# Layer 0 of a CIN tower two blocks ahead, and a partial contraction tile padded to 128 rows

### What does this kernel compute?

```python
# e: (512, 39, 32), embedding rows gathered from 39 tables
hidden = e
for i in range(3):                                  # W0 (39*39, 200), W1 and W2 (39*100, 200)
    z = einsum('bmd,bnd->bmnd', e, hidden).reshape(B, -1, D)
    cur = relu(einsum('bcd,co->bod', z, W[i]) + b[i][None, :, None])
    hidden, direct = (cur[:, :100], cur[:, 100:]) if i < 2 else (cur, cur)
    finals.append(direct)
z = concatenate(finals, axis=1).sum(-1)             # (512, 400)
h = concatenate([z, dense_ctx], axis=1)
h = relu(h @ W_top1 + b_top1)
h = relu(h @ W_top2 + b_top2)
y = h @ W_top3
```

### Which lines change?

Layer 0 (B) runs two blocks ahead of A in place of one: the first iteration is -2, and iteration i holds B of block i+2. The first two B phases are evacuated in the iteration that follows, right behind the next B phase's granules, and the second of them (iteration -1) accumulates in the two PSUM banks of C, which C first needs in iteration 1. The transposes and stores of x for the first 128 batch rows, and the gathers of the second, move later. The last tile of A and C is processed with all 128 rows instead of 61: its rows from 61 on are ones times ones, from buffers that are set to ones at the start, and the packed weight tile already holds zeros there.

```diff
@@ -20,6 +20,7 @@
 TG = 3
 QB, QA = 3, G + 1
 OFFSETS = QB + 2 * QA
+AHEAD = 2
 KTOP = HALF + DENSE // 4
 SLOTS = 6
 PAIRS = G // 2
@@ -55,11 +56,11 @@
 
 
 def exists(kind, i):
-    return {"A": 0 <= i <= BLOCKS - 1, "B": -1 <= i <= BLOCKS - 2, "C": 1 <= i <= BLOCKS}[kind]
+    return {"A": 0 <= i <= BLOCKS - 1, "B": -AHEAD <= i < BLOCKS - AHEAD, "C": 1 <= i <= BLOCKS}[kind]
 
 
 def block_of(kind, i):
-    return i + {"A": 0, "B": 1, "C": -1}[kind]
+    return i + {"A": 0, "B": AHEAD, "C": -1}[kind]
 
 
 def granule_tiles(kind, q):
@@ -71,21 +72,32 @@
 def turn_at(c, n):
 
     if c == 0:
-        return [(-2, 0), (-1, 4), (-1, 16), (0, 4)][n]
+        return [(-3, 0), (0, 4), (0, 14), (1, 4)][n]
     return PER_CHUNK * c - 4 + n // 2, 4 + 12 * (n % 2)
 
 
 def fetch_at(c, f):
 
     if c == 1:
-        return 1 + f // 4, (4, 10, 16, 22)[f % 4]
+        return 2 + f // 4, (4, 10, 16, 22)[f % 4]
     return PER_CHUNK * (c - 1) - 2 + f // 3, (4, 12, 20)[f % 3]
 
 
+def evac_at(table, kind, i):
+
+    if kind == "B" and i < 0:
+        return i + 1, QB
+    return i + (kind == "C"), table[kind]
+
+
+def acc_of(kind, i):
+    return "C" if (kind, i) == ("B", -1) else kind
+
+
 def build_counts():
 
     z, low_pool, low_dve, hidden, pair, spread, phase = {}, {}, {}, {}, {}, {}, {}
-    for i in range(-1, BLOCKS + 2):
+    for i in range(-AHEAD, BLOCKS + 2):
         for o in range(OFFSETS):
             kind, q = kind_at(o)
             if not exists(kind, i):
@@ -224,7 +236,7 @@
         def rows_of(kind, q):
             if kind == "B":
                 return K0 + 1
-            return P if q < G else EX + 1
+            return P
 
         def tiles_of(kind, q):
 
@@ -233,7 +245,7 @@
                          K0LAST if t == T0 - 1 else K0) for t in range(TG * q, min(T0, TG * q + TG))]
             base = T0 + (LT if kind == "C" else 0)
             if q == G:
-                return [(0, base + J * G, EX + 1, EX)]
+                return [(0, base + J * G, P, P)]
             return [(u, base + J * q + u, P, P) for u in range(J)]
 
         def before(o):
@@ -326,6 +338,10 @@
                 for pb, dst in enumerate(store_hidden_rows(hidden_dram[kind], block_of(kind, i))):
                     sp.dma_start(dst, hidden_t[32 * pb:32 * pb + 32, :, :, :]).then_inc(hidden_stored, 16)
 
+            def made(source, block):
+
+                return block - {"B": AHEAD, "A": 0}[source]
+
             def load_pair(kind, i, p):
 
                 if not exists(kind, i):
@@ -334,7 +350,7 @@
                 at = block_of(kind, i)
                 if p == 0:
 
-                    sp.wait_ge(hidden_stored, 16 * H_STORES * HIDDEN[source, i - 1])
+                    sp.wait_ge(hidden_stored, 16 * H_STORES * HIDDEN[source, made(source, at)])
                 k = PAIR[kind, i, p]
                 if k >= HR_SLOTS:
 
...
@@ -367,33 +383,37 @@
                              ).then_inc(hx_loaded, 16)
 
             store_x(0)
-            load_shifted(-1)
+            load_shifted(-AHEAD)
             sp.wait_ge(w_high, 1 + W_CHUNKS)
             sp.wait_ge(w_low, 1 + W_CHUNKS)
-            for i in range(-1, BLOCKS + 1):
+            for i in range(-AHEAD, BLOCKS + 1):
                 load_shifted(i + 1)
                 repeat_x("A", i + 1)
                 load_pair("A", i, 4)
+                if evac_at(POOL_AT, "B", i - 1) == (i, QB):
+                    store_hidden("B", i - 1)
                 load_pair("C", i, 0)
                 if (i, 4) in TURNS:
                     store_x(TURNS[i, 4])
                 for p in (1, 2, 3):
                     load_pair("C", i, p)
-                store_hidden("B", i)
+                if evac_at(POOL_AT, "B", i) == (i, POOL_AT["B"]):
+                    store_hidden("B", i)
                 load_extra("C", i)
                 repeat_x("C", i + 1)
                 load_pair("C", i, 4)
                 load_pair("A", i + 1, 0)
-                if (i, 16) in TURNS:
-                    store_x(TURNS[i, 16])
+                for o in (14, 16):
+                    if (i, o) in TURNS:
+                        store_x(TURNS[i, o])
                 for p in (1, 2, 3):
                     load_pair("A", i + 1, p)
                 store_hidden("A", i)
                 load_extra("A", i + 1)
-                if i == BLOCKS - 2:
+                if i == BLOCKS - AHEAD:
                     sp.wait_ge(x_turned, CHUNKS * SUBS)
                     sp.wait_ge(x_stored, 16 * X_STORES * CHUNKS * SUBS)
-                    sp.wait_ge(z_done, Z["B", BLOCKS - 2, QB - 1])
+                    sp.wait_ge(z_done, Z["B", BLOCKS - AHEAD - 1, QB - 1])
                     for dst, src in ((w1t, w_top1), (b1t, b_top1), (w2t, w_top2), (b2t, b_top2), (w3t, w_top3)):
                         sp.dma_start(dst, src).then_inc(top_loaded, 16)
 
...
@@ -508,17 +528,17 @@
                 if HIDDEN[kind, i] > 1:
 
                     act.wait_ge(hidden_turned, HIDDEN[kind, i] - 1)
-                act.activation(taken[:, :, 0:HALF], acc[kind][:, :, 0:HALF], ACT.Relu).then_inc(hidden_taken, 1)
+                act.activation(taken[:, :, 0:HALF], acc[acc_of(kind, i)][:, :, 0:HALF], ACT.Relu).then_inc(hidden_taken, 1)
 
             act.wait_ge(ones_ready, 1)
-            for i in range(-2, BLOCKS + 2):
+            for i in range(-AHEAD - 1, BLOCKS + 2):
                 for o in range(OFFSETS):
-                    for kind, di in (("C", -1), ("B", 0), ("A", 0)):
-                        if o == LOW_AT[kind]:
-                            copy_low(kind, i + di)
-                    for kind in "BA":
-                        if o == TAKE_AT[kind]:
-                            take_hidden(kind, i)
+                    for kind, j in (("C", i - 1), ("B", i - 1), ("B", i), ("A", i)):
+                        if evac_at(LOW_AT, kind, j) == (i, o):
+                            copy_low(kind, j)
+                    for kind, j in (("B", i - 1), ("B", i), ("A", i)):
+                        if evac_at(TAKE_AT, kind, j) == (i, o):
+                            take_hidden(kind, j)
                     if o == QB - 1:
                         spread_x("A", i, 0)
                     if o == QB + G - 1:
@@ -615,8 +635,7 @@
                 if q == G:
                     dve.wait_ge(hx_loaded, 16 * (2 * i + 1 - (i > 0) + (kind == "C" and exists("A", i))
                                                  if i < BLOCKS else 2 * BLOCKS))
-                    dve.tensor_tensor(zf[0:EX + 1, s, 0, :], xps[0:EX + 1, J, :], hx[0:EX + 1, :], ALU.mult
-                                      ).then_inc(z_done, 1)
+                    dve.tensor_tensor(zf[:, s, 0, :], xps[:, J, :], hx[:, :], ALU.mult).then_inc(z_done, 1)
                     return
                 k = PAIR[kind, i, q // 2]
                 if q % 2 == 0:
...
@@ -662,13 +681,14 @@
 
                     dve.wait_ge(hidden_taken, HIDDEN[kind, i])
                 first = 0 if kind == "C" else HALF
+                halves = acc[acc_of(kind, i)]
                 at = {"B": 0, "A": HALF, "C": 2 * HALF}[kind]
                 total = pooled[:, block_of(kind, i) // PER_CHUNK, at:at + UNITS - first]
-                dve.scalar_tensor_tensor(total, acc[kind][:, 0, first:UNITS], 0.0, total, ALU.max, ALU.add
+                dve.scalar_tensor_tensor(total, halves[:, 0, first:UNITS], 0.0, total, ALU.max, ALU.add
                                          ).then_inc(pooled_step, 1)
 
                 dve.wait_ge(pooled_step, PHASE[kind, i])
-                dve.scalar_tensor_tensor(total, acc[kind][:, 1, first:UNITS], 0.0, total, ALU.max, ALU.add
+                dve.scalar_tensor_tensor(total, halves[:, 1, first:UNITS], 0.0, total, ALU.max, ALU.add
                                          ).then_inc(pooled_done, 1)
 
             def turn_hidden(kind, i):
@@ -683,17 +703,17 @@
                               taken[:, :, :].rearrange("p e n -> p (e n)")).then_inc(hidden_turned, 1)
 
             turn_x(0)
-            for i in range(-1, BLOCKS + 2):
+            for i in range(-AHEAD, BLOCKS + 2):
                 for o in range(OFFSETS):
                     lk, lq, ldi = before(o)
                     if (lk, i + ldi, lq) in LOWD:
                         low_part(lk, i + ldi, lq)
-                    for kind, di in (("C", -1), ("B", 0), ("A", 0)):
-                        if o == SUM_AT[kind]:
-                            add_halves(kind, i + di)
-                        if o == POOL_AT[kind]:
-                            turn_hidden(kind, i + di)
-                            pool_direct(kind, i + di)
+                    for kind, j in (("C", i - 1), ("B", i - 1), ("B", i), ("A", i)):
+                        if evac_at(SUM_AT, kind, j) == (i, o):
+                            add_halves(kind, j)
+                        if evac_at(POOL_AT, kind, j) == (i, o):
+                            turn_hidden(kind, j)
+                            pool_direct(kind, j)
```

(21 more changed lines are left out.)

### What did one profiled run look like?

One profiled execution on the slowest core, in us unless ns is written; L12 is line 12 of the kernel. 1 busy time (PEld: TensorE's weight loads), 2 busy tenths in 40 slices (PEclk: granted clock), 3 DMA queues, 4 the chain that ended last, 5 costly groups with the idle time before them and its releaser, 6 DMA issues.

```text
span 2787.3 us, 52170 instructions
## 1 busy us (share of the span) xinstructions
PE 2669.7 (96%) x17732; PEld 2608.8 (94%) x17732; DVE 1964.8 (70%) x2721; ACT 1522.3 (55%) x2261; POOL 2156.6 (77%) x1376
## 2 busy tenths in 40 slices
PE   0599999999999999999999999999999999999998
PEld 0499999999999999999999999999999999999996
DVE  3377777776777777777777677777777777767772
ACT  2355555555655555555555555555565555555552
POOL 6488888877888888877888888887787777777771
PEclk9899999999999999999999999999999999999999
DMA  4454444445544444445544444444554444444430
GB/s 126 115 134 123 122 118 122 127 109 133 133 112 125 124 115 125 120 120 125 132 127 113 124 126 111 127 124 114 129 133 119 118 119 127 112 121 125 110 107 23
DMA packets 420310, 332.34 MB, mean 119 GB/s; under 512 B 209462, under 2 KB 336630, under 8 KB 419939
## 3 DMA queue, kind: packets, MB, share of 16 engines
q1 hardware_dynamic: 415055, 326.44, 45.1%
q0 software_dynamic: 4992, 2.57, 0.6%
HBM read 306.96 MB, written 21.89 MB: 118 GB/s over the span
## 4 chain that ended last, share of the span: by engine, by line
PE 94%; DMA 2%; SPq 1%; issue 1%; POOL 1%; DVE 1%; ACT 0%; POOLq 0%; DVEq 0%; ACTq 0%
PE acc_C L730 29%; PE acc_A L730 28%; PE acc_C L732 13%; PE acc_A L732 13%; PE acc_B L730 7%; PE acc_B L732 3%; DMA x_shifted<-w_swapped 1%; POOL z_low L425 1%; SPq L281 1%; DVE weights L576 0%; DMA x_repeated<-w 0%; PE acc_B L757 0%; PE acc_C L752 0%; PE x_spread L752 0%; DMA x_three_times<-x_transposed_dram 0%
## 5 line engine op out<-in xcount | busy, mean ns | idle before, releaser
L425 POOL TENSOR_TENSOR z_low<-z_full,z_high 128x768 fp32r<-128x768 f32 (+3 forms) x1216 | 1999.4, 1670 | 560.4 <-ACT z_high L459 556.8
L459 ACT ACTIVATE z_high<-z_full 128x768 fp32r<-128x768 f32 (+3 forms) x1216 | 934.0, 777 | 727.0 <-PE acc_C L732 319.3
L730 PE MATMUL acc_C<-weights,z_high 128*128 128x400 f32 (+1 forms) x3968 | 1184.4, 365 | 4.8 <-DVE z_low L643 4.8
L730 PE MATMUL acc_A<-weights,z_high 128*128 128x400 f32 (+1 forms) x3968 | 1179.9, 364 | 6.5 <-ACT z_high L459 4.4
L732 PE MATMUL acc_A<-weights,z_low 128*128 128x200 f32 (+1 forms) x3968 | 1011.6, 255 | 0.0
L732 PE MATMUL acc_C<-weights,z_low 128*128 128x200 f32 (+1 forms) x3968 | 1010.9, 255 | 0.0
L630 DVE TENSOR_TENSOR z_full<-x_spread,hidden_repeated 128x768 f32<-128x768 f32 x896 | 824.1, 947 | 259.1 <-issue 202.7
L730 PEld LDWEIGHTS acc_C<-weights,z_high 128*128 128x128 f32 (+1 forms) x3968 | 744.5, 188 | 27.7 <-issue 27.6
L730 PEld LDWEIGHTS acc_A<-weights,z_high 128*128 128x128 f32 (+1 forms) x3968 | 745.2, 188 | 18.8 <-issue 12.6
L732 PEld LDWEIGHTS acc_A<-weights,z_low 128*128 128x128 f32 (+1 forms) x3968 | 758.3, 191 | 0.0
L732 PEld LDWEIGHTS acc_C<-weights,z_low 128*128 128x128 f32 (+1 forms) x3968 | 757.5, 191 | 0.0
(11 more groups left out here) (56 smaller groups left out, 548.6 us busy)
## 6 DMA issues: line engine op xcount, KB each, us to landing
hidden_repeated<-hidden_dram_B SPq DMA_DIRECT2D x320, 240.0 KB
hidden_repeated<-hidden_dram_A SPq DMA_DIRECT2D x320, 240.0 KB
x_shifted<-x_transposed_dram SPq DMA_DIRECT2D x192, 273.0 KB
x_repeated<-x_transposed_dram SPq DMA_DIRECT2D x384, 120.0 KB
hidden_dram_B<-hidden_transposed SPq DMA_DIRECT2D x256, 32.0 KB
hidden_dram_A<-hidden_transposed SPq DMA_DIRECT2D x256, 32.0 KB
x_repeated<-x_transposed_dram SPq DMA_DIRECT2D x128, 60.0 KB
x_three_times<-x_transposed_dram SPq DMA_DIRECT2D x192, 39.0 KB
```

Source lines behind the costliest of these rows:

```text
L425: pool.tensor_tensor(zl[0:k, s, 0:n, :], full_of(*key)[0:k, 0:n, :], zh[0:k, s, 0:n, :].bitcast(f32), ALU.subtract).then_inc(low_pool, 1)
L459: act.activation(zh[0:k, s, 0:n, :], full_of(*key)[0:k, 0:n, :], ACT.Copy).then_inc(zh_done, 1)
L730: pe.matmul(acc[kind][:, e, 0:2 * UNITS], high, weights[0:k_high, w, :], start=(q == 0 and u == 0), stop=False)
```

### How long did it take before?

| what | value |
|---|---|
| median of 3 runs | 2790.28 us |
| profiled execution | 2789.08 us |
| span of the profile | 2787.3 us |
| TensorE, matmul | 2669.7 us, 96% |
| GpSimd | 2156.6 us, 77% |
| VectorE | 1964.8 us, 70% |
| ScalarE | 1522.3 us, 55% |
| granted TensorE clock, mean | 0.995 |

### What was expected?

TensorE, busy for 96% of the span, was taken to bound the kernel. From 2790 us, 46 us for the padding and 7 us for the start were subtracted, giving 2737 us, range 2727 to 2749.

### What happened to the run time?

New time over old: 0.9876, so faster.

The changed kernel takes 2756.18 us (median; 2754.15 to 2757.82) against 2790.23 us for the kernel before in the same comparison. The ratio is 0.9876, 95% interval 0.9864 to 0.9888: 34 us faster, where 53 us were forecast.

A forecast was written before the change was run, and what follows sets the result against it.

The forecast's parts named there:

- the padding's gain: Last tile of every A and C phase: 128 rows avoid the row-count switch, 2 x 64 x 0.36 = 46 us less.
- the start: First layer-0 and A phases: the new order shortens two TensorE waits, giving 7 us back of 15.
- the excess around the 61-row tile: TensorE steps at the end of A and C: 0.36 us, half entering the tile, half leaving, for switching row count.
- The strongest counter-argument: Excess belongs to the phase change; three layer-0 phases in a row delay the first A: about 2800 us; chance of slower 0.02.
- two waits of TensorE, 15 us together: Start: 10.8 us for GpSimd and 4.4 us of the first A shrink, partly replaced by waiting for x_shifted's single buffer.
- hardly waits: TensorE after layer 0 and the first A phase: busy 96% of the span, so its own sequence sets the time.

### Why was the prediction wrong: the padding's gain was right, the start was not, and a full queue was overlooked?

The main cause of the outcome is the padding. A tile of 61 rows between tiles of 128 cost TensorE 0.36 us on top of its regular steps, 0.18 us going in and as much coming out, in each of 128 A and C phases. The pauses stand in its weight load, 0.17 us at the first load of that tile and 0.18 us at the first load behind it. With 128 rows an iteration fell from 41.15 to 40.42 us, which is 46.7 us over 64 iterations. The whole change gave 34 us where 53 were forecast (2756.18 us, and 2737 us forecast); the padding alone gave 39 us (2752.28 against 2791.62 us), the new order alone cost 3 us (2794.88 us).

Right: that TensorE's sequence bounds the kernel, that the excess around the 61-row tile is the price of switching the row count and not a wait, and its size, forecast at 46 us. The strongest counter-argument, that the excess belongs to the change of phase, is refuted: with that tile at 65 rows instead of 61, and the same phases and granules, the steps are regular and the ratio to the kernel before is 0.9873, as good as 0.9870 at 128 (both with the old order). The 78-row tile of layer 0 had no excess before the change either (0.30 us from one of its high matmuls to the next). So the price is that of going from tiles of 128 rows to one of 61 and on to one of 118 or 128, and 65 rows are already on the cheap side. The Trainium skill, in TensorEngine Tiling (Array Packing), lists array arrangements of 128, 64 and 32 rows under Tiling Modes, and says under Key Properties that "Changing tiling mode (not just tile) drains the TensorE". The 0.18 us each way fit that; that a tile of 61 rows counts as another mode, and one of 65 does not, is a reading of these two runs, which show the cost and not the mode. What else lies between 61 and 65 was not tried.

Wrong, some 10 to 12 us: the prediction gave the new order a gain of 7 us at the start, because two waits of TensorE, 15 us together, would shrink "as stores of x no longer stand ahead". Those two waits did shrink, to 8.9 us around the added layer-0 phase. But the stores had only been moved. Three of them, 16 transfers and some 6.5 us of SyncE's queue each, now lay in the first two iterations with an A phase (one did before), where the queue also has to issue the hidden pairs. The queue had no pause from 102 to 179 us. In the second A phase VectorE waited 3.63 us for a store to land before it could transpose the next part of x, and 9.63 us for a pair that was issued late; behind them TensorE waited 2.9 and 3.5 us. So the waits up to 220 us summed to 22.5 us, as before (22.4 us), in more pieces, and behind the longer ones TensorE ran some matmuls at the lower clock: 48 slow high matmuls instead of 30, each 0.26 us longer, or 4.7 us; with the old order other traces have up to 37, so 3 to 5 us. With the stores moved out of these two iterations both waits went, the start's waits fell to 16.0 us, and the kernel took 2746.69 us. So the order does save about 6 us of waiting, if the stores do not take it back. The step that failed is that the prediction followed one queue entry out of the way and did not ask where it went; and it put the restarts at nothing.

Wrong, about 5 us: the prediction counted the padding's gain in full for every phase, 2 x 64 x 0.36 us, because TensorE "hardly waits", and has no term for the engines and the queue that must follow a shorter iteration. They follow on the average, and not behind the iterations that store x twice. There SyncE's queue is the tightest: already before, it had no pause of 0.5 us across the first such pair of iterations, and VectorE waited 8.1 us for a hidden pair, with 1.1 us reaching TensorE. With an iteration shorter by 0.73 us more of it reaches TensorE. In the changed kernel the iterations behind the stores are 6.6 us too long, against 1.9 us. With the padding on the old order and the stores of x one to an iteration, no wait reached TensorE from 220 to 2680 us, and the kernel took 2742.33 us, 49 us less than before.

No run has both repairs. The kernel with the stores out of the first two A phases still has some 8 us of long iterations; without them it would take about 2739 us, an estimate from these two runs, and close to the 2737 us forecast. So the sizes of both gains were about right, and what the prediction lacked was the queue.

A last microsecond went at the end: behind a wait of 4.8 us for the last C phase, which the kernel before has too, TensorE ran 11 high matmuls at the low clock instead of 6 (5 x 0.26 = 1.3 us). The prediction has no term for it.

### What carries over to other kernels?

Read the step from one matmul's start to the next around every tile whose shape differs from its neighbours'; a mean duration hides it, and filling a tile of 61 rows up with zero weights cost nothing here and saved 0.36 us each time. When the bounding engine gets faster, or work is moved, add up the issue time of each DMA queue in the worst iteration, not on the average: a queue for which the page gives no busy time can be the one without slack. Look also at what waits for a transfer to land before it can go on, as VectorE's transpose did here. And count a restart behind a wait at more than the wait, by what the rows show at the low clock.

### What was not expected of the hardware?

Issuing, more than moving, was the limit: one store of x held SyncE's queue for 6.3 to 6.9 us (16 transfers at some 0.4 us) in the first iterations. From 102 to 179 us, where that queue has no pause, the DMA engines were 32% to 77% busy in the stretches of 6 to 10 us. Their load shows in the landing all the same: the pair issued at 153.84 us, into a stretch at 75%, was there 5.6 us later, and the one issued at 139.84 us 3.7 us later. The Trainium skill, in Trainium Kernel Development and Optimization, section Key Constraints, says that issuing DMAs from several engines "only saves the sequencer's issue time". No run here issued them from a second engine, but issue time is what SyncE's queue lacks in those iterations.

The cost of the 61-row tile does not grow with the rows that are missing: 65 rows take the same steps of 0.29 us as 128, while 61 rows cost 0.36 us on top.
